# The inversion inside a delta layer held as 32x32 diagonal blocks

**Profiler page.** How to read it: one execution, slowest core, us unless ns; L and a number is a source line. 1 busy time by engine, 2 the same in 40 slices (tenths; PEclk the granted TensorE clock), 3 DMA queues, 4 the chain that set the end, 5 groups by cost and what they waited for, 6 DMA issues and landing times. The chain is left out here.

```text
span 5779.6 us, 175683 instructions
## 1 busy us (share of the span) xinstructions
PE 5140.9 (89%) x73680; PEld 3360.4 (58%) x73680; DVE 4117.6 (71%) x6338; ACT 2800.3 (48%) x5037; POOL 2354.0 (41%) x2148
## 2 busy tenths in 40 slices
PE   5969686868687877899999999999999999999997
PEld 3848484858575756455555555555555555555554
DVE  6565656565656565888887888787878878887784
ACT  4141414232323231566666666666666666666664
POOL 2222222222223231655555555555555555555551
PEclk8879887888788887999999999999999999999999
DMA  0000000000000000222332232223222322232222
GB/s 21 1 4 1 4 1 4 3 2 3 3 3 3 3 1 29 63 65 66 77 76 66 68 77 71 65 64 77 71 64 66 78 74 68 67 81 70 63 63 61
DMA packets 255868, 252.33 MB, mean 44 GB/s; under 512 B 29680, under 2 KB 248816, under 8 KB 254704
## 3 DMA queue, kind: packets, MB, share of 16 engines
q1 hardware_dynamic: 255088, 241.09, 16.6%
HBM read 29.71 MB, written 4.19 MB: 6 GB/s over the span
## 5 line engine op out<-in xcount | busy, mean ns | idle before, releaser
L1370 POOL TENSOR_TENSOR turn<-prod 128x512 f32<-128x512 f32 x768 | 982.2, 1279 | 1400.4 <-DVE prod L1410 1377.6
L1107 PE MATMUL banks<-w2s,xs 128*128 128x512 f32 x2304 | 1186.1, 597 | 37.7 <-DVE xs L1443 30.2
L1410 DVE TENSOR_TENSOR prod<-banks,tabs 128x1024 f32<-128x1024 f32 x768 | 939.9, 1224 | 335.4 <-PE banks L1107 322.3
L1379 POOL TENSOR_TENSOR turn<-turn,rs 128x512 f32<-128x512 f32 x768 | 794.9, 1056 | 285.8 <-ACT rs L1273 285.8
L661 POOL TENSOR_TENSOR ao<-at,msk 128x512 f32<-128x512 f32 x288 | 388.2, 1359 | 1050.6 <-PE banks L413 565.2
L1141 PEld LDWEIGHTS banks<-msk,turn 128*128 128x128 f32 x3072 | 352.7, 140 | 479.3 <-issue 381.9
L855 DVE TENSOR_TENSOR tr<-tr,banks 128x512 f32<-128x512 f32 x240 | 165.2, 688 | 511.1 <-PE banks L437 509.9
L615 ACT ACTIVATE p<-banks 128x512 f32<-128x512 f32 x288 | 172.0, 597 | 723.6 <-PE banks L413 723.6
L1422 DVE TENSOR_REDUCE ss<-sq 128x8 f32<-128x512 f32 x768 | 494.2, 678 | 10.7 <-ACT sq L1255 9.4
L1255 ACT ACTIVATE sq<-banks 128x512 f32<-128x512 f32 x768 | 456.6, 595 | 55.0 <-DVE prod L1410 21.1
L1141 PE MATMUL banks<-msk,turn 128*128 128x128 f32 x3072 | 471.8, 276 | 3.9 <-ACT qt L1288 2.3
(11 more groups left out here) (202 smaller groups left out, 9663.0 us busy)
## 6 DMA issues: line engine op xcount, KB each, us to landing
v<-v_tok SPq DMA_DIRECT2D x1152, 132.0 KB
v<-v_tok SPq DMA_DIRECT2D x384, 66.0 KB
v<-v SPq DMA_DIRECT2D x188, 132.0 KB, 2.4
w2s<-in_weights SPq DMA_DIRECT2D x10, 768.0 KB, 4.7
tabs<-in_rot SPq DMA_DIRECT2D x40, 128.0 KB, 3.3
w2s<-in_weights SPq DMA_DIRECT2D x1, 2713.5 KB, 10.9
w2s<-in_weights SPq DMA_DIRECT2D x10, 256.0 KB, 3.0
xin<-in_x SPq DMA_DIRECT2D x8, 256.0 KB, 2.8
```

The source lines that it names most:

```text
L1107: pe.matmul(a_bank(use), xs[:, t % 2, b * P:(b + 1) * P], w[:, at:at + 512], start=True, stop=True).then_inc(a_done, 1)
L1370: gp.tensor_tensor(turn[:, r % ROTS, :, :].rearrange(halves, s=2), prod[:, r % 2, 0, :, :].rearrange(halves, s=2), prod[:, r % 2, 1, :, :] ...
L1379: gp.tensor_tensor(turn[:, r % ROTS, :, :], turn[:, r % ROTS, :, :], along(rs[:, q % 2, b, :], DH), ALU.mult).then_inc(rot_done, 1)
L1410: v.tensor_tensor(prod[:, r % 2, :, :, :], a_bank(use).rearrange("p (h d) -> p h d", h=HU).unsqueeze(1) .to_broadcast([P, 2, HU, DH]), tab ...
```

**Timings so far.**

- median of three executions: 5776.93 us
- profiled execution: its own time: 5781.55 us
- profiled execution: span: 5779.6 us
- mean granted TensorE clock, share of full speed: 0.928
- TensorE matmul busy: 5140.9 us (89%)
- VectorE busy: 4117.6 us (71%)
- ScalarE busy: 2800.3 us (48%)
- GpSimd busy: 2354.0 us (41%)

**Task.**

```python
def step(S, inp):
    q_t, k_t, v_t, g_t, b_t = inp
    S = S * jnp.exp(g_t)[..., None, None]
    corr = jnp.einsum('bhk,bhkv->bhv', k_t, S)
    u = (v_t - corr) * b_t[..., None]
    S = S + k_t[..., None] * u[:, :, None, :]
    o_t = jnp.einsum('bhk,bhkv->bhv', q_t, S)
    return (S, o_t)
```

**Patch.** Levels 0 to 4 work on 32x32 diagonal blocks alone, stored side by side (`tc`: 128 partitions, 4 batches, 32 columns). Their products are 16 matmuls of 32x32 for a head instead of 4 of 128x128, and only one orientation is computed; the other comes from VectorE's transpose of 32x32 blocks. GpSimd's masked A is a quarter as large. Level 5 computes only the off-diagonal 32x32 blocks and level 6 only the 64x64 one, and the results are written negated into `tt` (and `th`, the untransposed upper half). ScalarE and GpSimd spread the compact blocks into `tt` and `th`. ScalarE takes A out of PSUM twice, compact (`atc`, four instructions) and whole (`at`).

```diff
 M_ID, M_LE, M_GT, M_MEAN, M_ONES, M_HEADS, M_OFF = 0, 1, 2, 3, 4, 5, 6
 NM = M_OFF + 2 * LEVELS
+BL = 32
+NBL = P // BL
+SMALL = 5
...
         at = sb("at", [P, 2, NB, P])
-        tmp = sb("tmp", [P, 2, NB, P])
+        atc = sb("atc", [P, 2, NB, BL])
+        tmp = sb("tmp", [P, 2, NB, BL])
         kt = sb("kt", [P, 2, NB, P])
         tt = sb("tt", [P, 2, NB, P])
-        tr = sb("tr", [P, 2, NB, P])
-        p1 = sb("p1", [P, 2, NB, P])
+        tc = sb("tc", [P, 2, 2, NB, BL])
+        th = sb("th", [P // 2, 2, NB, P // 2])
+        p1 = sb("p1", [P, 2, NB, P // 2])
         pm = sb("pm", [P, 4, NB, P])
-        ao = sb("ao", [P, 4, NB, P])
+        ao = sb("ao", [P, 2, SMALL, NB, BL])
...
+        small = msk[:, M_OFF:M_OFF + 2, :].rearrange("p a (k n) -> p (a k) n", n=BL)
+
+        def at_block(n):
+            return slice(n * BL, (n + 1) * BL)
...
+                v.memset(tt[:], 0.0)
+                v.memset(th[:], 0.0)
...
+                    def first_products(pair, i, n):
+
+                        for x in range(2):
+                            pe.wait_ge(t_ready, n[x])
+                            if i == 1 and pair:
+                                pe.wait_ge(r_ready, 2 * pair - 1 + x)
+                            if i < SMALL:
+                                pe.wait_ge(ao_ready, pair * 2 * (SMALL - 1) + 2 * (i - 1) + x + 1)
+                                for b in range(NB):
+                                    for k in range(NBL):
+                                        r = at_block(k)
+                                        last = pe.matmul(p[3 * x][r, b * BL:(b + 1) * BL], ao[r, x, i, b, :],
+                                                         tc[r, x, 0, b, :], start=True, stop=True,
+                                                         skip_group_check=True)
+                            elif i == SMALL:
+                                pe.wait_ge(at_ready, 2 * pair + x + 1)
+                                for b in range(NB):
+                                    for k in (1, 3):
+                                        r = at_block(k - 1)
+                                        last = pe.matmul(p[3 * x][at_block(k), b * BL:(b + 1) * BL],
+                                                         at[r, x, b, k * BL:(k + 1) * BL],
+                                                         tc[r, x, 0, b, :], start=True, stop=True,
+                                                         skip_group_check=True)
+                            else:
+                                pe.wait_ge(lower_spread, 2 * pair + x + 1)
+                                half = P // 2
+                                for b in range(NB):
+                                    last = pe.matmul(p[3 * x][half:P, b * half:(b + 1) * half],
+                                                     at[0:half, x, b, half:P], th[:, x, b, :],
+                                                     start=True, stop=True, skip_group_check=True)
+                            last.then_inc(p1_ready, 1)
+
+                    def second_products(pair, i, n):
+
+                        for x in range(2):
+                            pe.wait_ge(p1_taken, n[x])
+                            if i == 1 and pair:
+                                pe.wait_ge(u_taken, 2 * pair - 1 + x)
+                                pe.wait_ge(s_ready, 2 * pair - 1 + x)
+                            if i < SMALL:
+                                for b in range(NB):
+                                    for k in range(NBL):
+                                        r = at_block(k)
+                                        last = pe.matmul(p[3 * x + 2][r, b * BL:(b + 1) * BL], p1[r, x, b, 0:BL],
+                                                         tc[r, x, 1, b, :], start=True, stop=True,
+                                                         skip_group_check=True)
+                            elif i == SMALL:
+                                for b in range(NB):
+                                    r = at_block(1)
+                                    pe.matmul(p[3 * x + 1][r, b * BL:(b + 1) * BL], tc[r, x, 1, b, :],
+                                              p1[r, x, b, 0:BL], start=True, stop=True, skip_group_check=True)
+                                for b in range(NB):
+                                    for k in (1, 3):
+                                        r = at_block(k)
+                                        last = pe.matmul(p[3 * x + 2][at_block(k - 1), b * BL:(b + 1) * BL],
+                                                         p1[r, x, b, 0:BL], tc[r, x, 1, b, :],
+                                                         start=True, stop=True, skip_group_check=True)
+                            else:
+                                pe.wait_ge(upper_spread, 2 * pair + x + 1)
+                                half = P // 2
+                                for b in range(NB):
+                                    last = pe.matmul(p[3 * x + 2][0:half, b * half:(b + 1) * half],
+                                                     p1[half:P, x, b, :], tt[half:P, x, b, half:P],
+                                                     start=True, stop=True, skip_group_check=True)
+                            last.then_inc(delta_ready, 1)
 
                     pe.wait_ge(tap_ready, NCH)
                     norms(range(H1))
...
 
                         for i in range(1, LEVELS):
                             n = [pair * 2 * (LEVELS - 1) + 2 * (i - 1) + x + 1 for x in range(2)]
-                            for x in range(2):
-                                pe.wait_ge(t_ready, n[x])
-                                pe.wait_ge(ao_ready, n[x])
-                                if i == 1 and pair:
-                                    pe.wait_ge(r_ready, 2 * pair - 1 + x)
-                                for b in range(NB):
-                                    last = pe.matmul(p[3 * x][:, b * P:(b + 1) * P], ao[:, 2 * x + i % 2, b, :],
-                                                     tr[:, x, b, :], start=True, stop=True)
-                                last.then_inc(p1_ready, 1)
+                            first_products(pair, i, n)
                             if pair + 1 < H1 // 2 and 1 <= i <= 4:
                                 if i == 1:
                                     pe.wait_ge(kt_ready, 2 * pair + 2)
...
                                     mean_x()
                                 elif i == 4:
                                     variance(NEXT_LN, p[6])
-                            for x in range(2):
-                                pe.wait_ge(p1_taken, n[x])
-                                if i == 1 and pair:
-                                    pe.wait_ge(u_taken, 2 * pair - 1 + x)
-                                    pe.wait_ge(s_ready, 2 * pair - 1 + x)
-                                if i < LEVELS - 1:
-                                    for b in range(NB):
-                                        pe.matmul(p[3 * x + 1][:, b * P:(b + 1) * P], tt[:, x, b, :],
-                                                  p1[:, x, b, :], start=True, stop=True)
-                                for b in range(NB):
-                                    last = pe.matmul(p[3 * x + 2][:, b * P:(b + 1) * P], p1[:, x, b, :],
-                                                     tt[:, x, b, :], start=True, stop=True)
-                                last.then_inc(delta_ready, 1)
+                            second_products(pair, i, n)
 
                         for x, h in enumerate(heads):
                             for b in range(NB):
...
                                 turn_a(2 * pair + 2 + x)
                         for x, h in enumerate(heads):
                             pe.wait_ge(tri_ready, h + 1)
+                            pe.wait_ge(lower_spread, h + 1)
+                            pe.wait_ge(upper_spread, h + 1)
                             pe.wait_ge(r_ready, h + 1)
                             for b in range(NB):
                                 last = pe.matmul(p[3 * x + 1][:, b * DV:(b + 1) * DV], tt[:, x, b, :],
...
 
                     def take_at(h):
                         a.wait_ge(a_turned, h + 1)
+                        x = h % 2
                         if h >= 2:
-                            a.wait_ge(ao_ready, (h // 2) * 2 * (LEVELS - 1))
-                        a.activation(at[:, h % 2, :, :], blocks(p[6 + h % 2]), ACT.Copy).then_inc(at_ready, 1)
+                            a.wait_ge(ao_ready, (h // 2) * 2 * (SMALL - 1))
+                        for k in range(NBL):
+                            r = at_block(k)
+                            last = a.activation(atc[r, x, :, :], blocks(p[6 + x])[r, :, k * BL:(k + 1) * BL], ACT.Copy)
+                        last.then_inc(atc_ready, 1)
+                        a.activation(at[:, x, :, :], blocks(p[6 + x]), ACT.Copy).then_inc(at_ready, 1)
+
```

(117 more changed lines are left out.)

**Estimate beforehand.** TensorE was taken to set the pace in the delta layer's loop over three pairs of heads. 670 us less TensorE time, minus 190 hidden and 140 for the lower clock, gave 340 us gained: 5435 us, between 5310 and 5560.

**After the run.** Change in run time: -5.9%.

| | before | after |
|---|---|---|
| median of four executions | 5776.84 us | 5437.11 us (5435.35 to 5441.81) |
| ratio | | 0.9414, 95% interval 0.94 to 0.9428 |
| profiled execution: span | 5779.6 us | 5435.9 us |
| mean granted TensorE clock | 0.928 | 0.884 |

The account below looks back on a forecast made before the run.

Parts of the forecast that it names:

- The ceiling: Delta layer's loop over head pairs: inversion products 114.3 to 30 us a tile, 84 us less in 8 tiles, 670 us.
- 190 us hidden by the chain of steps and VectorE's mask work: Inversion levels: each a chain with VectorE steps, plus the next pair's unshortened mask work; hides about 190 us of gain.
- 140 us for the lower clock: Remaining TensorE products: more idling lowers the clock from 0.87 to 0.75, some 6 us a pair, 140 us in all.
- The other side: Sparse loop holds TensorE at lower clock throughout; a pair's remaining products cost 56 us, kernel about 5820 us; slower: 0.04.

**Why the prediction was right, and where its sum was not.**

The forecast was 5435 us; the change took the kernel from 5776.84 to 5437.11 us. The main cause of the gain is the one that was named: TensorE's time in the inversion. Over six whole tiles, with each moment counted once, its products kept TensorE busy for 102.9 us a tile before and 38.8 after. That is 64.1 us less a tile and 513 us less in eight tiles. That the kernel gained only 339.7 us is due to one thing above all: the other products, which the change leaves alone, grew by 24.1 us a tile (116.7 to 140.8), 193 us in eight tiles. The granted TensorE clock in those tiles fell from 0.83 to 0.69. Of the other products' time 57.5 us a tile stood at half clock before and 101.4 after; with that time counted at half, their work is nearly the same, 88 and 90 us. TensorE's idle time fell by 2.8 us a tile, 22 us in all. 513 - 193 + 22 = 342 us, to within 3 us of what was measured.

Point by point:

- **The ceiling, 670 us less TensorE time: 513 us measured.** Right in kind, 31% too large, at both ends. The busy times of three groups of products were added up to 114.3 us for one tile, though their records overlap where one group follows another; counted once they are 103.2. And a pair's inversion was put at 10 us after the change and took 12.9: levels 1 to 4 took 7.3 us (forecast 6.9), level 5 2.0 (1.1) and level 6 3.6 (2).
- **190 us hidden by the chain of steps and VectorE's mask work: this term was mis-sized, and its sign was wrong.** TensorE's idle time did not grow, 62.0 us a tile before and 59.2 after. There is a chain (with the turn issued twice the kernel took 5528.6 us, 91.5 more), and new waits did open in the emptied levels. But old ones closed. TensorE's waits for VectorE in the pair loop, over the six tiles (us in total, times, longest), first before, then after:

```profile
PE banks L353 <- DVE pm L811: 57.8, 18, 3.8
PE banks L413 <- DVE tt L857: 43.5, 90, 0.5
...
PE banks L413 <- DVE tt L830: 26.6, 12, 4.5
```

```profile
PE banks L366 <- DVE pm L906: 42.6, 18, 2.6
...
PE banks L421 <- DVE th L926: 33.7, 21, 2.5
...
PE banks L405 <- DVE tc L947: 23.1, 53, 0.5
```

The wait for the first T of a pair (26.6 us) is gone, those between levels are shorter (43.5 to 30.8, of which 7.7 stand before level 5 and not in the rows), so is that for the mask work (57.8 to 42.6), and a wait before level 6 of its own is new (33.7). VectorE's busy time in a tile fell from 168.8 to 122.4 us. The forecast counted the new waits and not the old ones that go.

- **140 us for the lower clock: 193 us measured.** The mechanism was right and the size a quarter too small. It was reckoned as a drop of the mean, 0.87 to 0.75. In fact 18.1 of the 24.1 us a tile sit in one place, from the first product with the state behind level 6 to the last with `u`: TensorE is busy there nearly all the time in both kernels, and the stretch takes 36.9 us a tile before and 55.0 after, at 0.50 from end to end. The records of the products with the state take 401 ns or 402 against 275 to 282 before. That the clock goes with TensorE's activity was read from two stretches of 20 us, busy 19.5 us at 0.94 and 10.9 at 0.67. A third stretch of the same trace doesn't fit, and neither does the dense one after the change:

```profile
1930.00:1950.00 20.00, 19.52 (x117) 19.20 (x118) 8.65 (x18) 3.60 (x7) 7.14 (x7) 0.68 0.01 2
```

- The sum forecast was 670 - 190 - 140 = 340 us; the measured terms are 513 + 22 - 193 = 342 us. The time was hit to 2 us because the errors cancel: the direction rests on the mechanism, the closeness is luck.
- **The other side, TensorE at its lower level throughout and 5820 us.** It didn't happen to the whole change, but such a loss is real: the two last levels alone, done on the kernel before, made it slower, 5841.85 us against 5774.94. Ten useless products in the wait before level 6 took back 47 of those 67 us.

That the clock is the cause and not only goes along with it is shown best by the runs that only add work. Ten useless products before level 6 in two of three pairs made the changed kernel 37 us faster (5399.84 us), with level 6's records at 252 ns instead of 317 and those of the products with the state at 355 instead of 402. Moving the products with the state from behind level 6 into level 3 saved 96.6 us (5340.49 us) with no work removed; there cheaper records (310 and 307 ns) and a filled wait come together, and no run separates them. The filler on top of that move saved another 73.8 us (5266.72 us), twice what it brings alone: the products that make `u` then take 0.89 us a head instead of 1.71, and the records of those with `u` 350 to 357 ns on average instead of 401. With the filler in the third pair as well it was 5245.32 us, ratio 0.909 to the kernel before (0.9075 to 0.9106). More work in the levels themselves did not bring the clock back: with the small products issued twice the kernel took 5694.91 us, and the stretch behind level 6 stayed at 0.50.

A part that the prediction didn't have: GpSimd's masks are a quarter as large and disturb VectorE less. Putting an operation of the old size back beside them cost 30.7 us (5467.83 us), with VectorE's `gm` operation (the mask times a head's gates) at 635 ns instead of 431. How much of the 339.7 us this is was not sized exactly.

Left open: whether the off-diagonal form of the two last levels helps within the changed kernel; only the version on the kernel before was run, where it loses. Why the clock stays at half through a stretch in which TensorE is busy all the time is not known either, nor what TensorE waited for when the small products were issued twice.

**What to carry to other kernels.**

Taking products out of a loop whose other engines keep their pace made TensorE's work smaller here and its clock lower, and the bill came in the dense stretch behind the emptied one. Price such a removal by the rows of the stretch that follows at both clock levels, and when a change is made, look at the records of products it did not touch. Independent products belong into the wait; if there are none, a few useless ones may pay, as they did here by 37 to 74 us. And measure a repeated loop from one landmark to the same landmark some turns later: a window that is a little too wide holds an extra piece of work, and added groups count overlapping records twice.

**What the runs showed of the hardware.**

- A granted clock of 0.50 lasted through whole stretches of 17.3 to 18.9 us in which TensorE was busy all the time by the records (mostly products of 128x32, two records of 401 ns each), in all 18 pairs of six tiles.
- The clock fell with short waits: in the pair shown of the changed kernel the longest idle stretches of TensorE were 2.6 us (in level 3) and 2.5 us (before level 6), and the clock went from 1.00 to 0.50 within both.
- Ten more products made a kernel faster four times: by 37, 47 and 74 us (in three kernels, in two pairs of three), and by 15 to 21 us more in the third pair, which had no wait to hide them; ten beyond those in the two pairs cost 12 to 16 us.
- The second products of a level for both heads on 32x32 tiles, 64 records of some 204 ns, took 0.75 us together at full clock (11.7 ns a record) and 1.08 us at half clock, behind the 2.6 us wait.
- VectorE's `gm` operation of 128x128 took 273 ns at the shortest and 1249 at the longest beside GpSimd operations of 128x512 that take 1228 ns.
